# Banded attention on one core: PV on 32-row parts with VectorE's transposes, instead of TensorE transposes of P

## The chip, the cores and the metric

One Trainium2 core runs the whole program. The metric is the device time in microseconds (us) from one launch, median of three runs. TensorE does the matrix products, VectorE, ScalarE and GpSimd the elementwise work; GpSimd can't reach PSUM, the memory that TensorE writes. DMAs are issued from SyncE's queue (SP).

## The reference

```python
x = input                                   # (2, 128, 256, 256): batch, row, position, channel
g = group_norm(x, 32 groups, eps=1e-5)      # mean and variance over row, position and 8 channels
qkv = g @ w_in.T + b_in                     # for each of the 256 rows of 256 positions
q, k, v = split(qkv); 4 heads of 64
s = q @ k.T / 8;  s[|i - j| > 16] = -inf    # band of 33 keys
out = softmax(s) @ v
result = x + out @ w_out.T + b_out
```

## The kernel before, in words

Two rows of 256 positions make a *pair*, a ring of 512 tokens; 128 pairs are worked through in order. A first stage reads batch 0 and takes its statistics (TensorE transposes, VectorE bn_stats), then the weights are scaled by the inverse deviation and split into a high and a low part, so that three fp32r products stand for one fp32 product (`three`, line 423). Statistics of batch 1 are taken by VectorE during the pairs of batch 0 (`take_nats`, `gather`).

Each engine has its own written order of work (`step`, one for SP, PE, ACT, POOL and DVE), run once for each pair `t` and joined by semaphores alone. The bodies of two loops hold two pairs each; the first 8 pairs of batch 0, its last 8 and the last two pairs stand outside the loops. TensorE's order in a step is: scores of pair t, PV of pair t-1 (`weigh_v`), projections q, k, v of pair t+1, transposes of P of pair t (`turn_p`), output projection of pair t-1.

A query block has 32 queries and a window of 64 keys; 16 blocks and 4 heads make the score tile of 128 lanes (4 heads x 32 queries) by 16 x 64. `scores` (line 489) works on 64-row x 32-column parts of the array, 64 products for a pair; the profile shows each fp32 product as two records. The softmax is: mask, row maximum, subtraction (DVE), one Exp over 1024 columns (ACT, line 636), sum, reciprocal, division (DVE, lines 860 to 868), transposes of 128x128 on TensorE (line 521), and four copies of ScalarE into `probT` (line 645), which holds zeros where a key half is not the block's. `weigh_v` (line 524) contracts over 128 keys, so that v is needed at two alignments: `v_even`, and `v_odd`, shifted by 32 tokens by three DMAs from `v_even` (line 355). x is turned by VectorE (line 823), its high part rounded by ScalarE (line 602), its low part made by VectorE (line 813); GpSimd wraps 16 tokens (line 714) and adds the bias `b_out` to the residual (line 707), which waits until VectorE's division of the pair is done. PSUM has 4 banks `ring0` to `ring3`, two of `ps_s` and two of `ps_o`.

## Time and profile before

| what | value |
|---|---|
| median of 3 runs | 2165.36 us (2164.94 to 2166.28) |
| profiled execution | 2165.59 us, span of its trace 2163.8 us |
| granted TensorE clock, mean | 0.992 of 2.4 GHz |
| TensorE busy | 97% of the span |
| VectorE, ScalarE, GpSimd busy | 78%, 56%, 16% |
| DMA traffic | 338 MB, mean 156 GB/s |

The span runs from the first to the last instruction of the trace. A busy share is a mean over stages; TensorE's products are pipelined, so its records overlap and a busy engine need not be at its peak. The time that a series of products costs is read from the start of its first record to the start of the next series.

### The profile page before, as it was taken

Reading aid. Unit: us, or ns where it says so; the run is one execution under the profiler, and the core shown is the slowest. Engines: PE = TensorE matmul, PEld = TensorE weight load, DVE = VectorE, ACT = ScalarE, POOL = GpSimd, SP = SyncE. Lnnn points to the kernel's source line nnn. Section 1 sums busy time; section 2 is a strip of 40 time slices with the busy share of each in tenths; the row PEclk is TensorE's granted clock in tenths of the full one; section 3 lists DMA queues with packets and bytes.
Section 4 is the critical chain, followed back from the end, with each engine's and each line's share of the span. In section 5 each row is a group of like instructions: output and inputs, shape, how many; then the busy total and the mean of one; then the engine's idle time right before and its main releaser. Section 6 shows DMA issues by size and latency. Waiting matters only on the chain.

```text
span 2163.8 us, 85149 instructions
## 1 busy us (share of the span) xinstructions
PE 2097.5 (97%) x35344; PEld 1913.3 (88%) x35344; DVE 1696.4 (78%) x2728; ACT 1207.8 (56%) x1810; POOL 342.6 (16%) x262
## 2 busy tenths in 40 slices
PE   7699999999999999999999999999999999999997
PEld 7588899999999999998888999999999999999997
DVE  8889988888888888889786767767676777767675
ACT  0055565556656555655555555555655555665554
POOL 0011111111111111111111111111111111111111
PEclk9899999999999999999999999999999999999999
DMA  9957867767676666765444545445454544545442
GB/s 389 313 138 192 202 159 172 164 165 174 155 176 161 171 161 166 173 158 145 117 129 127 140 123 141 131 132 140 126 141 121 142 130 134 137 126 142 122 133 88
DMA packets 504542, 338.38 MB, mean 156 GB/s; under 512 B 282368, under 2 KB 483744, under 8 KB 500384
## 3 DMA queue, kind: packets, MB, share of 16 engines
q1 hardware_dynamic: 504480, 337.48, 59.0%
q8 instruction: 48, 0.79, 0.2%
q14 instruction: 14, 0.11, 0.0%
HBM read 203.18 MB, written 67.11 MB: 125 GB/s over the span
## 4 chain that ended last, share of the span: by engine, by line
PE 94%; DMA 3%; DVE 1%; issue 1%; ACT 1%; SPq 0%; DVEq 0%; ACTq 0%
PE ring L374 67%; PE ps_o L374 12%; PE ps_s L374 8%; PE ring L521 5%; DMA stat_x<-in_x 3%; PE ring L385 1%; ACT probT L645 0%; ACT xT L602 0%; DVE stat L782 0%; DVE stat_x L757 0%; DVE oT L845 0%; DVE stat_x L759 0%; DVE nat_sum L760 0%; SPq L290 0%; ACT L586 0%
## 5 line engine op out<-in xcount | busy, mean ns | idle before, releaser
L374 PE MATMUL ring<-xT,w_hi 128*128 128x512 f32 x2048 | 655.1, 401 | 11.4 <-DVE w_lo L808 7.6
L707 POOL TENSOR_TENSOR res<-res,b_out 128x1024 f32<-128x1024 f32 x128 | 310.2, 2424 | 1336.4 <-DMA res<-in_x 709.2
L374 PEld LDWEIGHTS ring<-xT,w_hi 128*128 128x128 f32 x2048 | 376.5, 189 | 99.3 <-DVE w_lo L808 7.6
L813 DVE SCALAR_TENSOR_TENSOR xT<-x_turn,neg_mean,xT 128x1024 fp32r<-128x1024 f32 x128 | 171.4, 1339 | 298.1 <-ACT xT L602 297.9
L374 PE MATMUL ring<-xT,w_lo 128*128 128x512 f32 x1024 | 404.8, 395 | 0.0
L654 ACT ACTIVATE oT<-ps_o,b_in 128x512 fp32r<-128x512 f32 x256 | 162.2, 685 | 426.6 <-PE ps_o L374 426.6
L374 PE MATMUL ring<-wo_hi,oT 128*128 128x256 f32 x2048 | 385.5, 283 | 2.2 <-DVE oT L845 2.2
L374 PE MATMUL ring<-w_hi,xT 128*128 128x256 f32 x2048 | 384.7, 281 | 0.0
L374 PEld LDWEIGHTS ring<-w_hi,xT 128*128 128x128 f32 x2048 | 323.3, 188 | 5.3
L374 PEld LDWEIGHTS ring<-wo_hi,oT 128*128 128x128 f32 x2048 | 321.4, 189 | 2.4 <-DVE oT L845 2.4
L645 ACT ACTIVATE probT<-ring 64x512 f32<-64x512 f32 x512 | 301.9, 590 | 13.4 <-PE ring L521 4.1
L374 PE MATMUL ring<-w_lo,xT 128*128 128x256 f32 x1024 | 288.5, 282 | 0.0
L374 PE MATMUL ring<-wo_lo,oT 128*128 128x256 f32 x1024 | 284.7, 278 | 0.0
L629 ACT ACTIVATE v_even<-ring 128x512 f32<-128x512 f32 x256 | 153.0, 598 | 198.1 <-PE ring L374 198.0
L610 ACT ACTIVATE k_sb<-ring,b_in 128x512 f32<-128x512 f32 x256 | 176.1, 689 | 140.1 <-PE ring L374 140.1
L374 PEld LDWEIGHTS ring<-xT,w_lo 128*128 128x128 f32 x1024 | 193.6, 189 | 44.2
L830 DVE TENSOR_TENSOR score<-ps_s,mask 128x1024 f32<-128x1024 f32 x128 | 156.6, 1224 | 88.6 <-PE ps_s L374 88.5
L602 ACT ACTIVATE xT<-x_turn,neg_mean 128x1024 fp32r<-128x1024 f32 x128 | 146.2, 1142 | 96.6 <-DVE x_turn L823 96.6
L374 PEld LDWEIGHTS ring<-w_lo,xT 128*128 128x128 f32 x1024 | 192.1, 188 | 5.6
L374 PEld LDWEIGHTS ring<-wo_lo,oT 128*128 128x128 f32 x1024 | 194.2, 190 | 0.0
L856 DVE TENSOR_TENSOR res<-ring,res 128x512 f32<-128x512 f32 x256 | 174.7, 686 | 22.7 <-PE ring L374 15.5
L374 PE MATMUL ps_s<-k_sb,q_sb 64*32 64x64 f32 x16384 | 190.6, 225 | 0.7 <-issue 0.7
(71 smaller groups left out, 2708.5 us busy)
## 6 DMA issues: line engine op xcount, KB each, us to landing
xr<-in_x SPq DMA_DIRECT2D x512, 128.0 KB, 3.6
res<-in_x SPq DMA_DIRECT2D x128, 512.0 KB, 4.5
out<-res SPq DMA_DIRECT2D x128, 512.0 KB, 3.4
v_odd<-v_even SPq DMA_DIRECT2D x128, 384.0 KB, 3.5
stat_x<-in_x SPq DMA_DIRECT2D x32, 1024.0 KB, 7.5
nat_x<-in_x SPq DMA_DIRECT2D x64, 512.0 KB, 5.5
v_odd<-v_even SPq DMA_DIRECT2D x128, 96.0 KB, 3.2
v_odd<-v_even SPq DMA_DIRECT2D x128, 32.0 KB, 3.1
```

The costliest lines, as they stand in the source:

```text
L374: return pe.matmul(o, l, r, start=start, stop=stop)
L385: last = pe.transpose(ring_bank[bank][:, P * j:P * (j + 1)], stat_x[:, n, 4 * u + j].rearrange("p (l k) -> p k l", k=KH)[:, k], unit[:])
L521: last = pe.transpose(ring_bank[2 + s][:, P * i:P * (i + 1)], prob[:, at:at + P], unit[:])
L602: act.activation(xT[:, pair.slot(2), 0, :, HALO:], x_turn[:], ACT.Identity, bias=neg_mean[b][:, 0:1]).then_inc(xhi_made, 1)
L610: act.activation(k_sb[:, m], ring_bank[2 + m][:], ACT.Identity, bias=b_in[:, KH + m:KH + m + 1]).then_inc(k_kept, 1)
L629: act.activation(v_even[:, half, 2 * u:2 * u + 2], ring_bank[u][:].rearrange("p (t c) -> p t c", c=C), ACT.Identity).then_inc(v_kept, 1)
L645: act.activation(probT[lanes, s, :, :, c], ring_bank[2 + s][lanes].rearrange("p (i h q) -> p i h q", h=HEADS, q=QB), ACT.Identity).then_in ...
L654: act.activation(oT[:, 0, k], ps_o[:, k], ACT.Identity, bias=b_in[:, 2 * KH + k:2 * KH + k + 1]).then_inc(ohi_made, 1)
L707: pool.tensor_tensor(res[:, at], res[:, at], b_out[:].unsqueeze(1).broadcast_to([P, TT, C]), ALU.add).then_inc(res_made, 1)
L813: dve.scalar_tensor_tensor(out=xT[:, pair.slot(2), 1, :, HALO:], in0=x_turn[:], scalar=neg_mean[b][:, 0:1], in1=xT[:, pair.slot(2), 0, :, ...
L830: dve.tensor_tensor(score[:], ps_s[:].rearrange("p s a b -> p (s a) b"), mask[:].rearrange("p (a b) -> p a b", b=KB), ALU.add).then_inc(s_ ...
L856: dve.tensor_tensor(y, ring_bank[u][:], y, ALU.add).then_inc(y_kept, 1)
```

## The change

Scores move to PSUM banks of the ring, and `ps_o` takes four banks. The first row of a pair uses copies of q and k whose lane halves are swapped by four DMAs (`swap_lanes`, before each pair's scores), so that head h's scores of both rows stand on lanes 32h to 32h+31. Scores have their sign turned (QSCALE negative, mask +1e30, minimum instead of maximum), so that 16 Exps of 64 columns take the minimum as bias and add up the sums themselves; subtraction and sum on VectorE go. VectorE turns the probabilities (two halves of 512 columns) and v (projected transposed, 1024 columns from PSUM) in 32x32 blocks, so that a head's keys stand on its 32 lanes. PV is 72 products on parts of 32 rows x 64 columns, accumulated where two key blocks meet. The transposes of P on TensorE, ScalarE's copies of P and of v and the DMAs of v go. Wider weights `w_out` are kept in two lane orders, and v's bias is carried into `b_out` once. x is centred in place by ScalarE, and GpSimd makes both its high and its low part (`split_x`). v is projected after the output projection. The residual on GpSimd no longer waits for the division.

```diff
-        v_even = sb("v_even", [P, 2, TT, C])
-        v_odd = sb("v_odd", [P, 2, TT, C])
+        q_swap = sb("q_swap", [P, KH, HB, QB])
+        k_swap = sb("k_swap", [P, KH, WINDOW])
+        v_sb = sb("v_sb", [P, 2, NB, D])
-        ring_bank = [psum(f"ring{i}", [P, RING]) for i in range(4)]
-        ps_s = psum("ps_s", [P, 2, HB, KB])
-        ps_o = psum("ps_o", [P, KH, RING])
+        ring = psum("ring", [P, 2 * KH, RING])
+        ps_o = psum("ps_o", [P, KH * TOGETHER, RING])
...
 @@ block.sync, step @@
                 load_res(t)
                 if exists(t + 1):
-                    move_v(t + 1)
+                    swap_lanes(t + 1)
+                next_nat(t, b)
                 if later(t - 1):
                     store(t - 1)
-                next_nat(t, b)
...
+            def swap_lanes(pair):
+                sp.wait_ge(q_kept, pair.counts(KH))
+                for c in range(2):
+                    sp.dma_start(q_swap[D * c:D * (c + 1)], q_sb[D * (1 - c):D * (2 - c), :, 0:HB]
+                                 ).then_inc(swapped, 16)
+                sp.wait_ge(k_kept, pair.counts(KH))
+                for c in range(2):
+                    sp.dma_start(k_swap[D * c:D * (c + 1)], k_sb[D * (1 - c):D * (2 - c), :, 0:WINDOW]
+                                 ).then_inc(swapped, 16)
...
@@ block.tensor @@
+            def project_v(pair, b):
+                weights_split(pair, b, 3)
+                for m in range(KH):
+                    pe.wait_ge(k_kept, pair.over(1) * KH + m + 1)
+                    last = turned_product(pair, b, KH * (1 - pair.slot(2)) + m, 2 * KH + m, slice(0, RING))
+                last.then_inc(v_done, 1)
...
             def scores(pair):
                 pe.wait_ge(k_kept, pair.counts(KH))
+                pe.wait_ge(swapped, pair.counts(SWAPS * 16))
...
+            def weigh_v(pair):
+                pe.wait_ge(p_turned, pair.counts(2))
+                pe.wait_ge(v_turned, pair.counts())
...
+                for m in list(range(0, HB + 1, 2)) + list(range(1, HB, 2)):
+                    first, end = max(m - 1, 0), min(m + 1, HB)
+                    for s in range(TOGETHER):
                         for h in range(HEADS):
+                            c = h % 2 if s else 1 - h % 2
+                            p0 = KB * (HB * s + m) - QB * (m > 0)
+                            lanes = slice(QB * h, QB * (h + 1))
+                            last = mm(ps_o[D * c:D * (c + 1), TOGETHER * (h // 2) + s, QB * first:QB * end],
+                                      v_sb[lanes, at, (HB * s + m) % NB], probT[lanes, p0:p0 + QB * (end - first)],
+                                      start=m == 0, stop=m == HB - 1)
...
@@ block.tensor, step @@
                     project_k(t + 1, batch_of(t + 1, b))
-                    project_v(t + 1, batch_of(t + 1, b))
                 average_lanes(t)
-                turn_p(t)
                 if later(t - 1):
                     project_out(t - 1)
+                if exists(t + 1):
+                    project_v(t + 1, batch_of(t + 1, b))
...
@@ block.scalar @@
+            def exponent(pair, s):
+                act.wait_ge(peak_found, pair.counts())
                 if later(pair - 1):
+                    act.wait_ge(p_turned, (pair - 1).over(1) * 2 + s + 1)
+                for n in range(HB * s, HB * (s + 1)):
+                    last = act.activation(prob[:, KB * n:KB * (n + 1)], score[:, n], ACT.Exp, bias=peak[:, n:n + 1],
+                                          scale=-1.0, accum_out=total[:, n:n + 1])
+                last.then_inc(exp_done, 1)
...
             def step(t, b):
                 if later(t - 1):
                     o_high(t - 1)
-                exponent(t)
+                exponent(t, 0)
                 if exists(t + 1):
                     keep_q(t + 1)
                     keep_k(t + 1)
-                    keep_v(t + 1)
+                if exists(t + 2):
+                    centre_x(t + 2, batch_of(t + 2, b))
...
+                exponent(t, 1)
...
@@ block.gpsimd, called for pair t + 2 ahead of residual(t) @@
+            def split_x(pair):
+                pool.wait_ge(x_centred, pair.counts())
...
+                pool.tensor_copy(xT[:, h, 0, :, HALO:], x_turn[:]).then_inc(xhi_made, 1)
+                pool.wait_ge(xhi_made, pair.counts())
+                pool.tensor_tensor(xT[:, h, 1, :, HALO:], x_turn[:], xT[:, h, 0, :, HALO:].bitcast(F32),
+                                   ALU.subtract).then_inc(xlo_made, 1)
...
@@ block.vector @@
+            def turn_v(pair):
+                dve.wait_ge(v_done, pair.counts())
...
+                dve.transpose(v_sb[:, pair.slot(2)].rearrange("p n (e d) -> p e n d", e=KH),
+                              ring[:, bank_set(1 - pair.slot(2))].rearrange("p e (n j) -> p e n j", j=QB)
+                              ).then_inc(v_turned, 1)
...
+            def divide_exps(pair, s):
+                dve.wait_ge(exp_done, pair.over(1) * 2 + s + 1)
+                blocks = slice(HB * s, HB * (s + 1))
+                dve.reciprocal(total[:, blocks], total[:, blocks]).then_inc(total_inverted, 1)
...
+                dve.tensor_tensor(p, p, total[:, blocks].unsqueeze(2).broadcast_to([P, HB, KB]),
                                   ALU.mult).then_inc(p_made, 1)
...
+                dve.transpose(probT[:, cols], prob[:, cols]).then_inc(p_turned, 1)
...
             def step(t, b):
+                turn_v(t)
                 mask_scores(t)
                 find_peaks(t)
-                shift_scores(t)
+                if exists(t + 2):
+                    turn_x(t + 2)
                 if later(t - 1):
                     o_low(t - 1)
-                sum_exps(t)
-                divide_exps(t)
-                if exists(t + 2):
-                    turn_x(t + 2)
+                divide_exps(t, 0)
                 take_nats(t, b)
                 gather(t)
-                if exists(t + 2):
-                    x_low(t + 2, batch_of(t + 2, b))
                 if later(t - 1):
                     keep_y(t - 1)
+                divide_exps(t, 1)
```

## Rows read from the trace of the kernel before

**Rows 1.** page, busy time by engine; the chain that ended last by line
```profile
PE 2097.5 (97%) x35344; PEld 1913.3 (88%) x35344; DVE 1696.4 (78%) x2728; ACT 1207.8 (56%) x1810; POOL 342.6 (16%) x262
...
PE ring L374 67%; PE ps_o L374 12%; PE ps_s L374 8%; PE ring L521 5%; DMA stat_x<-in_x 3%; PE ring L385 1%; ACT probT L645 0%; ACT xT L602 0%; DVE stat L782 0%; DVE stat_x L757 0%; DVE oT L845 0%; DVE stat_x L759 0%; DVE nat_sum L760 0%; SPq L290 0%; ACT L586 0%
```

**Rows 2.** windows: us, then each engine's busy us, clock, DMA share, GB/s
```profile
600.00:800.00 200.00, 199.33 (x3472) 182.27 (x3472) 169.93 (x361) 119.16 (x179) 34.36 (x26) 1.00 0.69 165
...
1400.00:1600.00 200.00, 199.23 (x3351) 181.90 (x3357) 143.01 (x153) 119.95 (x180) 34.54 (x26) 1.00 0.49 132
```

**Rows 3.** TensorE timeline of one pair: start us, us, line, operation, count
```profile
1505.18 1.49 PE L374 MATMUL ps_s<-k_sb,q_sb 64*32 64x64 f32 x128
...
1506.69 1.15 PE L374 MATMUL ps_o<-probT,v_even 128*64 128x64 f32 x32
...
1508.70 0.73 PE L374 MATMUL ring<-xT,w_hi 128*128 128x512 f32 x2
...
1514.36 0.28 PE L374 MATMUL ring<-w_hi,xT 128*128 128x256 f32 x1
...
1517.20 1.03 PE L521 MATMUL ring<-unit,prob 128*128 128x128 f32 x8
...
1517.99 0.36 PE L374 MATMUL ring<-wo_hi,oT 128*128 128x256 f32 x1
...
1520.91 1.49 PE L374 MATMUL ps_s<-k_sb,q_sb 64*32 64x64 f32 x128
```

**Rows 4.** ScalarE by group: busy us, mean ns of one | idle before
```profile
L602 ACT ACTIVATE xT<-x_turn,neg_mean 128x1024 fp32r<-128x1024 f32 x128 | 146.2, 1142 | 96.6 <-DVE x_turn L823 96.6
...
L589 ACT ACTIVATE scrap<-b_in 128x1 f32<-128x1 f32 x2 | 0.4, 204 | 0.0
```

**Rows 5.** timeline of ScalarE in the same pair
```profile
1510.47 1.06 ACT L636 ACTIVATE prob<-score 128x1024 f32<-128x1024 f32 x1 [0.40 <-DVE score L839]
...
1511.44 1.25 ACT L618 ACTIVATE q_sb<-ring,bq 128x512 f32<-128x512 f32 x2
```

**Rows 6.** groups of VectorE, 1400 to 1600 us
```profile
L823 DVE STREAM_TRANSPOSE x_turn<-xr 128x1024 f32<-128x1024 f32 x13 | 16.1, 1237 | 0.0
...
L868 DVE TENSOR_TENSOR prob<-prob,total 128x1024 f32<-128x1024 f32 x13 | 15.9, 1224 | 0.4
...
L830 DVE TENSOR_TENSOR score<-ps_s,mask 128x1024 f32<-128x1024 f32 x12 | 14.7, 1225 | 9.2 <-PE ps_s L374 9.2
...
L863 DVE RECIPROCAL total<-total 128x16 f32<-128x16 f32 x13 | 3.3, 253 | 0.5
...
L856 DVE TENSOR_TENSOR res<-ring,res 128x512 f32<-128x512 f32 x25 | 17.2, 687 | 0.8
```

**Rows 7.** groups of GpSimd over the span
```profile
L707 POOL TENSOR_TENSOR res<-res,b_out 128x1024 f32<-128x1024 f32 x128 | 310.2, 2424 | 1336.4 <-DMA res<-in_x 709.2 <-DVE prob L868 627.2
...
L714 POOL CAST xT<-xT 128x64 fp32r<-128x64 f32 x128 | 30.4, 237 | 467.9 <-DVE xT L813 467.9
...
L699 POOL MEMSET probT<- 128x2048 f32 x1 | 1.8, 1808 | 0.0
```

**Rows 8.** timeline at 177 us; then line 813, ns min/median/max
```profile
177.75 2.39 POOL L707 TENSOR_TENSOR res<-res,b_out 128x1024 f32<-128x1024 f32 x1 [11.54 <-DMA res<-in_x]
...
177.91 3.31 DVE L813 SCALAR_TENSOR_TENSOR xT<-x_turn,neg_mean,xT 128x1024 fp32r<-128x1024 f32 x1
...
L813 DVE SCALAR_TENSOR_TENSOR xT<-x_turn,neg_mean,xT x128: 1243/1285/3306, 102.0 to 2118.1; 128x1024 fp32r<-128x1024 f32 x128
```

**Rows 9.** a DMA issue in the timeline; DMA issues, KB each, us to landing
```profile
1502.90 0.59 SPq L362 DMA_DIRECT2D v_odd<-v_even  x1
...
v_odd<-v_even SPq DMA_DIRECT2D x13, 96.0 KB, 3.2
```

**Rows 10.** timeline: the first scores; chain of waits: the last scores
```profile
117.60 1.49 PE L374 MATMUL ps_s<-k_sb,q_sb 64*32 64x64 f32 x128
...
2135.63 1.43 PE ps_s L374 x91
```

More of the change, by code:

```diff
@@ L18 @@
 EPS = 1e-5
-MASKED = -1e30
+MASKED = 1e30
 QB = 32
@@ L26 @@
 CHUNK = 4
-def block_order(ring):
-    return [(q0, q0) for half in range(2) for q0 in range(QB * half, ring, KB)]
 def constants(seq):
@@ L37, in constants @@
     mask = np.full((P, ring // QB, KB), MASKED, np.float32)
-    for blk, (q0, k0) in enumerate(block_order(ring)):
-        q = (q0 + np.arange(QB)) % ring
-        k = (k0 - BAND + np.arange(KB)) % ring
+    for n in range(ring // QB):
+        q = QB * n + np.arange(QB)
+        k = (QB * n - BAND + np.arange(KB)) % ring
         keep = (np.abs(q[:, None] - k[None, :]) <= BAND) & (q[:, None] // seq == k[None, :] // seq)
-        mask[:, blk][np.tile(keep, (HEADS, 1))] = 0.0
+        mask[:, n][np.tile(keep, (HEADS, 1))] = 0.0
     unit = np.eye(P, dtype=np.float32)
@@ L210, in banded_attention @@
         v_done = sem("v_done")
-        v_kept = sem("v_kept")
-        v_moved = [sem(f"v_moved{i}") for i in range(2)]
+        v_turned = sem("v_turned")
+        swapped = sem("swapped")
         s_done = sem("s_done")
@@ L384, in turn_chunk @@
                     for j in range(4):
-                        last = pe.transpose(ring_bank[bank][:, P * j:P * (j + 1)],
+                        last = pe.transpose(ring[:, bank, P * j:P * (j + 1)],
                                             stat_x[:, n, 4 * u + j].rearrange("p (l k) -> p k l", k=KH)[:, k], unit[:])
@@ L405, in average_groups, with carry_bias @@
                 last.then_inc(fin_pe, 1)
+            def carry_bias():
+                pe.wait_ge(late_in, 16 * LATE)
+                for k in range(KH):
+                    last = mm(ps_o[:, 0, 0:C],
+                              b_in[:, 2 * KH + k:2 * KH + k + 1].broadcast_to([P, P]), w_out[:, 1, k],
+                              start=k == 0, stop=k == KH - 1)
+                last.then_inc(bias_carried, 1)
             def average_lanes(t):
                 if at_step(t, MEET):
-                    pe.wait_ge(s_masked, t.counts())
+                    pe.wait_ge(olo_made, (t - 1).counts())
                     pe.wait_ge(fin_dve, SUMMED)
@@ L489, in scores @@
             def scores(pair):
-                pe.wait_ge(q_kept, pair.counts(Q_OPS))
                 pe.wait_ge(k_kept, pair.counts(KH))
+                pe.wait_ge(swapped, pair.counts(SWAPS * 16))
+                if later(pair - 2):
+                    pe.wait_ge(y_kept, (pair - 2).counts())
+                else:
+                    pe.wait_ge(q_kept, pair.counts(KH))
+                stand_alone(pe, pe_idle, pair)
+                at = pair.slot(2)
+                for n in range(HB):
+                    for s, (q, k) in enumerate(((q_swap, k_swap), (q_sb, k_sb))):
+                        for h in range(HEADS):
+                            half = h % 2 if s else 1 - h % 2
+                            lanes = slice(D * half, D * (half + 1))
+                            blk = HB * s + n
+                            o = ring[QB * h:QB * (h + 1), KH * at + s].rearrange("p (n k) -> p n k", k=KB)
+                            last = mm(o[:, n], q[lanes, h // 2, blk], window(k[lanes, h // 2], QB * blk, KB))
@@ L509, in scores @@
-                last.then_inc(s_done, 1)
-            def turn_p(pair):
-                pe.wait_ge(p_made, pair.counts())
-                for s in range(2):
-                    if exists(pair + 1):
-                        pe.wait_ge(k_kept, (pair + 1).over(1) * KH + s + 1)
-                    else:
-                        pe.wait_ge(p_kept, pair.over(1) * P_OPS)
-                    for i in range(TT):
-                        at = HB * KB * s + P * i
-                        last = pe.transpose(ring_bank[2 + s][:, P * i:P * (i + 1)], prob[:, at:at + P], unit[:])
-                    last.then_inc(p_turned, 1)
@@ L524, in weigh_v @@
[L524 to L539 removed]
+                at = pair.slot(2)
@@ L888, in _ @@
             dve.wait_ge(late_in, 16 * LATE)
-            for k in range(KH):
+            dve.wait_ge(bias_carried, 1)
+            turn_x(Pair(1))
+            dve.tensor_tensor(b_out[:], ps_o[:, 0, 0:C], b_out[:], ALU.add).then_inc(bias_added, 1)
+            for k in range(TOGETHER):
                 dve.wait_ge(wo_high_made, k + 1)
```

286 lines of the change are left out of this document (101 added, 185 removed).

## The prediction, made before the changed kernel was run

> **What bounds the kernel now.** I read the page first: TensorE is busy for 97% of the span, and the chain that ended last runs over its lines alone but for a few per cent [rows 1]. A busy TensorE can still wait inside its records, so the second view is the windows, one in each batch: 199.3 of 200 us busy, the granted clock 1.00 (the level of 2.4 GHz), and the same for both batches although VectorE has 27 us more work in the first [rows 2]. So no other engine paces the loop. The third view is TensorE's timeline of one pair [rows 3], read from start to start: scores 1506.69 - 1505.18 = 1.51 us, PV 2.01, q and k 5.66, v 2.84, transposes of P 0.79, output projection 2.92; sum 15.73, and the next scores follow without a gap. From the first scores to the last are 127 periods, (2135.63 - 117.60) / 127 = 15.89 on average [rows 10]; the 0.16 over the steady pair comes from the pairs with extra statistics, and I leave it as it is. What the change makes of the time is therefore 127 times the new period less 15.73, if TensorE still sets it, and the other engines' own ring of waits if it does not.
>
> **TensorE, part by part.** Removed: the transposes, 0.79. v is projected in 12 products of 512 columns instead of 24 of 256; q and k show 24 such products in 5.66, so 12 cost 2.83, against 2.84: nothing. Scores keep count and part size, 1.51. PV: 9 key blocks x 2 rows x 4 heads = 72 products, two records each as in the scores (64 products, 128 records), so 144 records in place of 64. The trace has no 32x64 part. Dear end: PV of before, 2.01 / 64 = 31.4 ns a record, 4.52 us. Cheap end: that rate with eight parts side by side instead of two, 7.9 ns, 1.13 us. I take the scores' rate, 1.51 / 128 = 11.8 ns, since they too run on eight parts: 1.70 us. Sum: 1.51 + 1.70 + 5.66 + 2.92 + 2.83 = 14.62 (ends 14.05 and 17.44), 1.1 less than now.
>
> A rule of the Trainium skill speaks against this: TensorEngine Tiling (Array Packing), section Instruction Overhead, has each matmul cost about 60 cycles however few its columns. By it, as an estimate, 144 records would take 3.6 us at 2.4 GHz and PV would get dearer. The scores' 11.8 ns a record [rows 3] is half of that, so for packed parts the trace does not bear it out; its outcome is the third rival.
>
> **The softmax ring.** Exp is now 16 instructions, eight before q and k are kept and eight after x is centred; the pair's second division can't start before the last of them, and the next pair's VectorE work (turn v, mask, minimum) is queued behind that division, and the next Exp behind the minimum. That is a ring over ScalarE and VectorE, and its length is a period that no TensorE saving can beat.
> - One Exp of 64 columns, e: a column costs (1060 - 204) / 1023 = 0.84 ns if the 1.06 us of 1024 columns is set against the 204 ns of one [rows 4, 5], so 54 ns. Issue: two q copies of 512 columns take 1.25 us where one is about 0.68, so the second starts 0.57 after the first: 0.57 - 0.43 = 0.14 beyond its columns [rows 5]. That makes 0.20. The trace shows no reading out of a sum: at least nothing, at most another small instruction of 204 ns without overlap, and if the Exps did not overlap either 0.35 more in all. So e lies between 0.20 and 0.55; I take 0.30, half of a small instruction for the sum.
> - Ring: 16e; q and k kept 4 x 0.57 = 2.3; centring 1024 columns 1.14, of which 1.0 before the next may start [rows 4]; a handover 0.1; reciprocal of 8 about 0.2, product of 512 columns 0.69, turn of 512 columns 0.69, with gaps 1.7; turn of v 1.25, mask 1.25, minimum 1.25 [rows 6]. Sum 8.85 + 16e = 13.65.
> - The lock. GpSimd now splits x, and while it reads, a VectorE instruction with two inputs in SBUF stands still: line 813 takes 1285 ns, but 3306 when line 707 starts 0.16 before it, and ends 1 us after that one [rows 8]. The division's product is such an instruction; mask, output and low part of o take one input from PSUM. GpSimd starts when x is centred: a copy of 1024 columns (between the cast's 0.24 and line 707's 2.42; by the memset's 0.79 ns a column 1.0), then the difference, 2.42 like line 707 [rows 7]. The difference ends 8e + 7.0 after the ring's start, the product wants to begin at 16e + 3.65, so it waits 3.35 - 8e = 0.95 us, each pair. The ring becomes 12.2 + 8e = 14.6.
>
> The page ScalarE: Activation LUTs of the Trainium skill, section What ACT_TABLE_LOAD costs, gives 280 ns + 0.833 ns a column with a pointer bias, 93 of it overlapped. By it, as an estimate, an Exp is 0.24 without its sum, and with my 0.10 for the sum the ring would be 14.9 us, and the time 2064.
>
> TensorE's 14.62 and the ring's 14.6 are alike, and two that wait for each other lose a little: I take 14.7.
>
> **Waits that I cost at nothing, and their cover.** The swap DMAs stand on SP behind the x and residual loads of the step, which wait for things long past; each issue holds SP for 0.6 us and lands 3.2 after its start [rows 9]. From k kept, scores are ready 0.6 + 3.2 = 3.8 later, against output and v projection, 5.75 after k's last product, of which keeping k takes 0.8: 1.1 us of cover. The full circle is scores 1.5, PV 1.7, o's high part 1.2, eight Exps 2.4, keeping 2.4, swap 3.8: 13.1 with handovers. Behind the swaps on SP wait batch 1's statistics loads and the store, due a step later. The output projection waits for q kept, which is 0.6 us ahead. GpSimd's work is 1.0 + 2.42 + 0.24 + 2.42 = 6.1 us a pair of 14.7; the residual is needed half a period later. VectorE's sum falls by some 1.0 us a pair: off go two passes of 1.2 and x's low part of 1.3, on come v's turn of 1.24 and the turn of P of 1.4. VectorE's statistics in batch 0 fall between the two divisions, where it would wait for y. v's bias, the wider weights and the halved scaling are paid once.
>
> **Sum.** 127 x (14.7 - 15.73) = -131 us. Ahead of the first pair the swaps (3.8) are not covered, and GpSimd's split of x holds up the weights' scaling: +4, between 0 and 8. Behind the last scores (28 us) the 16 Exps of 4.8 stand against one of 1.06, two passes of 1.2, the transposes and the four copies: 0, give or take 4. From the profiled execution's 2165.6 (its span and 1.8 around it; the median of the runs is 0.2 lower): 2038 us.
>
> **Rivals.**
> 1. TensorE alone is late, the ring is not: the product slips ahead of GpSimd's difference or the sum is free (13.65 or less), and PV runs at 7.9 ns. Period 14.05: -213 + 4, 1956 us. For it: TensorE has set every steady pair so far. Against it: the product meets the difference for any e under 0.42.
> 2. The swaps land late. In batch 0 the DMAs are 69% busy [rows 2]; if a swap takes 5.5 us instead of 3.2, cover gone, the period is about 15.2: 2102 us. Against it: the moves of v that it replaces land in 3.2 us, at the same place in the step.
> 3. PV's records cost what they cost before, 31.4 ns: 17.44 a pair, 127 x 1.71 = +217, 2387 us. For it only that the weights have 64 columns as then, and the scores' 32. The rule of the Trainium skill's TensorEngine Tiling (Array Packing), Instruction Overhead, would come out on this side.
> 4. The other side: Exp with its sum is dear. Place: the ring on ScalarE and VectorE. Price 16e. From e = 0.43 on, 8.85 + 16e is over 15.73 and the kernel is slower, however much TensorE saves: at 0.46, 16.2 us a pair, 2230; at the dear end of 0.55, 17.65, 2413, and a product that then meets GpSimd's residual makes it worse. For it: an instruction that no row shows. Against it: it needs a read-out as long as a whole small instruction that overlaps with nothing.
>
> **How the numbers follow.** Forecast 0.44, its own range 1990 to 2100 (e from 0.24 to 0.36, PV from 1.2 to 2.2 us); rival 1 0.18, rival 2 0.13, rival 3 0.06, rival 4 0.19. The predicted time is the forecast's, 2038. The range of 1960 to 2240 leaves out rival 3, half of rival 4 and the low edge of rival 1, under 2 in 10. A difference of 0.2% (4 us) is about what can be told from none here. Faster: forecast, rivals 1 and 2, 0.75, and the cheapest of rival 4 near its turning point, of which 0.03 is the same and 0.01 faster; slower: the rest of rival 4 and rival 3, 0.21.
>
> **What would show it.** In the profile after: no records of a transpose on TensorE in the loop; PV's 144 records start to end in 1.7 us; an Exp every 0.30 us; the division's second product stretched from 0.69 to about 1.6 us with GpSimd's difference across it, and the first one not; TensorE idle for some tenths ahead of PV, released by the turn of P. Wrong would be: TensorE waiting for the swaps ahead of the scores (rival 2), PV over 2.5 us (rival 3), Exps over 0.43 apart (rival 4), or a product that is not stretched.

## The result, and the profile after

| kernel | median us | range | runs | span profiled | mean granted clock |
|---|---|---|---|---|---|
| before | 2165.82 | 2164.94 to 2167.10 | 4 | 2163.8 | 0.992 |
| after | 2132.11 | 2124.00 to 2139.84 | 4 | 2131.0 | 0.966 |

The ratio is 0.9843, 95% interval 0.9806 to 0.9881: 34 us faster, where 127 were forecast. The sign is right and the time lies in the range, but three quarters of the gain are missing. The first thing to read is the page of the kernel after, the busy time by engine and the chain by line, against [rows 1]:

```profile
PE 1970.1 (92%) x43028; PEld 1691.4 (79%) x43028; DVE 1629.7 (76%) x2735; ACT 1268.0 (60%) x4882; POOL 804.0 (38%) x517
...
PE 52%; ACT 20%; DVE 16%; issue 6%; ACTq 0%; DVEq 0%
PE ring L380 45%; ACT prob L623 12%; PE ps_o L380 7%; DVE prob L844 4%; DVE peak L814 3%; DVE v_sb L821 3%; DVE score L809 3%; ACT x_turn L599 3%; ACT q_sb L614 3%; ACT k_sb L606 2%; DVE probT L850 2%; DVE total L841 1%; ACTq L621 0%; DVE res L835 0%; DVE stat_x L741 0%
```

TensorE is no longer busy all the time, and the chain now runs through Exp, the division and the minimum, as the softmax ring said. But 6% of it, some 130 us, is "issue": time in which an engine stood still and no semaphore explains why. Before it was 1%, in the chain by engine, which [rows 1] leaves out:

```profile
PE 94%; DMA 3%; DVE 1%; issue 1%; ACT 1%; SPq 0%; DVEq 0%; ACTq 0%
```

About half of the 130 us are short hand-overs in the loops (3.8% of the chain from 1400 to 1600 us). Ahead of the first loop, from 120 to 310 us, "issue" is 20.8% of the chain.

**The loops came out as forecast.** TensorE around one pair of the second loop, to be set against [rows 3]; start, duration, operation, count, and the idle time ahead of it:

```profile
1491.42 0.26 PE L380 MATMUL ring<-k_swap,q_swap 64*32 64x64 f32 x4
...
1493.27 1.74 PE L380 MATMUL ps_o<-probT,v_sb 32*64 32x32 f32 x144 [0.36 <-DVE probT L850]
1494.93 0.73 PE L380 MATMUL ring<-xT,w_hi 128*128 128x512 f32 x2
...
1506.17 0.26 PE L380 MATMUL ring<-k_swap,q_swap 64*32 64x64 f32 x4
```

From scores to scores is 1506.17 - 1491.42 = 14.75 us (over the looped pairs 14.77), and PV takes 1494.93 - 1493.27 = 1.66. TensorE waits 0.36 for the turn of P. The engines that hold it up, to be set against [rows 5 to 8]: two Exps with the reading of their sums on ScalarE; the second division of one pair and the first of the next on VectorE; GpSimd's copy and difference.

```profile
1502.72 0.34 ACT L623 ACTIVATE prob<-score,peak 128x64 f32<-128x64 f32 x1
1502.95 0.20 ACT L623 ACTIVATION_READ_ACCUMULATOR prob<-score,peak 128x1 f32 x1
1503.05 0.34 ACT L623 ACTIVATE prob<-score,peak 128x64 f32<-128x64 f32 x1
...
1505.75 1.40 DVE L844 TENSOR_TENSOR prob<-prob,total 128x512 f32<-128x512 f32 x1
...
1514.54 0.69 DVE L844 TENSOR_TENSOR prob<-prob,total 128x512 f32<-128x512 f32 x1
...
1503.07 1.04 POOL L688 CAST xT<-x_turn 128x1024 fp32r<-128x1024 f32 x1 [8.27 <-ACT x_turn L599]
1504.19 2.41 POOL L690 TENSOR_TENSOR xT<-x_turn,xT 128x1024 fp32r<-128x1024 f32 x1
```

An Exp comes every 0.33 us (1502.72, 1503.05). GpSimd's difference runs from 1504.19 to 1506.60; the product that begins inside it at 1505.75 takes 1.40, the one with nothing beside it 0.69.

**The written-out pairs did not.** The first scores start at 119.85, the last at 2100.83 (before: [rows 10]):

```profile
119.85 0.26 PE L380 MATMUL ring<-k_swap,q_swap 64*32 64x64 f32 x4 [1.12 <-issue]
...
2100.83 0.26 PE L380 MATMUL ring<-k_swap,q_swap 64*32 64x64 f32 x4
```

That is (2100.83 - 119.85) / 127 = 15.60 a pair, 0.83 over the steady pair, together 105 us; before it was 0.16, together 20. From the starts of the scores, one pair after the other, counted from 0: pair 0 takes 13.9 us, pair 1 24.8, pairs 2 to 9 take 19.9 to 20.9, pairs 56 to 65 take 17.0 to 23.0, pair 126 18.3, all others 14.5 to 14.8. The slow ones are the pairs whose code stands outside the loops, and the first turn of each loop. In the kernel before the same pairs take 15.6 to 17.5, but for pair 0 (12.6) and one of 20.8. The waits of TensorE, whole run, of before and of after (waited for: us in total, times, longest):

```profile
PE ps_o L374 <- issue: 10.2, 12, 1.4
```

```profile
PE ps_o L380 <- issue: 59.6, 23, 4.3
PE ps_o L380 <- DVE probT L850: 43.7, 109, 3.0
...
PE ring L380 <- issue: 7.4, 3, 5.2
```

The wait for P (0.4 in each of the looped pairs) was in the forecast; 23 stops of PV on nothing were not. One of them, at 160 us, between the first scores of its pair and of the next, with SyncE's issues beside it:

```profile
158.61 0.26 PE L380 MATMUL ring<-k_swap,q_swap 64*32 64x64 f32 x4
...
160.02 0.74 PE L380 MATMUL ps_o<-probT,v_sb 32*64 32x32 f32 x46
164.60 1.78 PE L380 MATMUL ps_o<-probT,v_sb 32*64 32x64 f32 x98 [3.84 <-issue]
166.31 1.22 PE L380 MATMUL ring<-xT,w_hi 128*128 128x512 f32 x2
...
179.28 0.26 PE L380 MATMUL ring<-k_swap,q_swap 64*32 64x64 f32 x4
...
157.27 0.64 SPq L359 DMA_DIRECT2D out<-res  x1
157.97 4.43 SPq L313 DMA_DIRECT2D xr<-in_x  x4
```

After 46 of 144 records of PV, whose operands were all there, TensorE stands for 3.84 us. The first two q products behind it take 1.22 instead of 0.73. The windows say why (us, then busy time, clock, DMA share, GB/s): two of loops, to be set against [rows 2], one of the written-out start, and three of this stop and what follows it.

```profile
600.00:800.00 200.00, 194.72 (x4610) 167.24 (x4609) 174.00 (x375) 130.63 (x512) 87.44 (x56) 1.00 0.71 182
1400.00:1600.00 200.00, 194.73 (x4608) 167.15 (x4607) 148.18 (x164) 130.20 (x508) 87.10 (x56) 1.00 0.59 146
230.00:400.00 170.00, 152.05 (x3318) 129.55 (x3317) 131.73 (x326) 97.48 (x377) 62.85 (x40) 0.94 0.63 162
160.00:166.00 6.00, 2.16 (x148) 2.00 (x144) 4.45 (x4) 0.00 (x0) 1.52 (x1) 0.78 0.96 240
164.00:170.00 6.00, 5.40 (x107) 4.51 (x107) 1.71 (x2) 3.58 (x18) 0.00 (x0) 0.50 0.38 103
166.00:174.00 8.00, 8.00 (x54) 6.42 (x41) 5.03 (x23) 5.72 (x21) 0.00 (x0) 0.74 0.22 66
```

With TensorE's stop its granted clock falls to the level of 1.2 GHz for some microseconds, 0.50 from 164 to 170 us; the mean from 166 to 174 us is 0.74. So this pair costs 20.67 us (158.61 to 179.28), 5.92 over the steady one: 4.63 more from PV to q (166.31 - 160.02 against 1.66), 1.73 more in the products behind it, and 0.44 less ahead of PV, where nothing is waited for now.

What ends a stop is in the trace of the DMAs. The queue q8, of the kind "instruction", moves packets of 16,384 bytes, 48 of them before and 58 after (q14, of the same kind, moves a few smaller ones). One starts at 162.25, takes 0.92, and 1.43 us after its end PV goes on; in the next pairs it starts at 183.07 and 202.90, and TensorE goes on at 185.61 and 205.28. Each of the 23 stops of PV has such a packet 2.2 to 2.8 us ahead of the record that ends it, and so has each of the 12 before (2.2 to 2.6). From the end of this stop on, from one stop's end to the next, TensorE works off 768, 512, 768, 768, 512, 768, 512 and 256 instructions (weight loads, products and the waits of its queue), all multiples of 256. If a packet is such a block, it has 64 bytes for each, as an estimate. I read this as TensorE running out of instructions. In the loops it does not run out: from 400 to 1000 us the queues of the DMAs are

```profile
q1 hardware_dynamic: 192197, 106.82, 69.8%
```

and no packet of q8 is among them, though the data queue is busier there than on average (61.1%).

### The profile page after: what moved, and what is told of

It is laid out like the page before. It is cut to its first block, busy times and chain, and to the rows that moved or that the text cites. A ratio compares the mean times of both kernels' runs of the same rounds, so it can differ in the third digit from the quotient of the medians.

```text
span 2131.0 us, 102847 instructions
## 1 busy us (share of the span) xinstructions
PE 1970.1 (92%) x43028; PEld 1691.4 (79%) x43028; DVE 1629.7 (76%) x2735; ACT 1268.0 (60%) x4882; POOL 804.0 (38%) x517
## 3 DMA queue, kind: packets, MB, share of 16 engines
q1 hardware_dynamic: 551872, 341.94, 61.1%
## 4 chain that ended last, share of the span: by engine, by line
PE 52%; ACT 20%; DVE 16%; issue 6%; ACTq 0%; DVEq 0%
PE ring L380 45%; ACT prob L623 12%; PE ps_o L380 7%; DVE prob L844 4%; DVE peak L814 3%; DVE v_sb L821 3%; DVE score L809 3%; ACT x_turn L599 3%; ACT q_sb L614 3%; ACT k_sb L606 2%; DVE probT L850 2%; DVE total L841 1%; ACTq L621 0%; DVE res L835 0%; DVE stat_x L741 0%
## 5 line engine op out<-in xcount | busy, mean ns | idle before, releaser
L380 PE MATMUL ring<-xT,w_hi 128*128 128x512 f32 x3072 | 994.7, 406 | 10.7 <-DVE w_lo L794 9.3
L623 ACT ACTIVATE prob<-score,peak 128x64 f32<-128x64 f32 x2048 | 682.9, 340 | 71.2 <-DVE peak L814 71.2
L380 PEld LDWEIGHTS ring<-xT,w_hi 128*128 128x128 f32 x3072 | 573.8, 193 | 136.6 <-DVE w_lo L794 9.4
L380 PE MATMUL ring<-xT,w_lo 128*128 128x512 f32 x1536 | 616.5, 401 | 0.0
L623 ACT ACTIVATION_READ_ACCUMULATOR prob<-score,peak 128x1 f32 x2048 | 394.0, 192 | 0.0
L380 PE MATMUL ps_o<-probT,v_sb 32*64 32x64 f32 (+1 forms) x18432 | 235.9, 239 | 103.7 <-issue 59.6
L380 PEld LDWEIGHTS ring<-wo_hi,oT 128*128 128x128 f32 x2048 | 321.7, 190 | 10.2 <-DVE oT L827 5.1
L380 PEld LDWEIGHTS ps_o<-probT,v_sb 32*64 32x64 f32 x18432 | 217.6, 135 | 123.6 <-issue 117.0
L690 POOL TENSOR_TENSOR xT<-x_turn,xT 128x1024 fp32r<-128x1024 f32 x128 | 310.5, 2425 | 10.3
L844 DVE TENSOR_TENSOR prob<-prob,total 128x512 f32<-128x512 f32 x256 | 263.2, 1028 | 8.8
L380 PE MATMUL ring<-k_sb,q_sb 64*32 64x64 f32 x8192 | 187.6, 226 | 5.2 <-issue 5.2
```

Source lines behind the costliest of these rows:

```text
L380: return pe.matmul(o, l, r, start=start, stop=stop)
L623: last = act.activation(prob[:, KB * n:KB * (n + 1)], score[:, n], ACT.Exp, bias=peak[:, n:n + 1], scale=-1.0, accum_out=total[:, n:n + 1])
L690: pool.tensor_tensor(xT[:, h, 1, :, HALO:], x_turn[:], xT[:, h, 0, :, HALO:].bitcast(F32), ALU.subtract).then_inc(xlo_made, 1)
L844: dve.tensor_tensor(p, p, total[:, blocks].unsqueeze(2).broadcast_to([P, HB, KB]), ALU.mult).then_inc(p_made, 1)
```

## The experiments

All times are medians; "before" is the kernel before in the same series, 2161.7 to 2165.7.

| run | median us | range | ratio to before, 95% | stops of PV on issue: us, times |
|---|---|---|---|---|
| 1 eight more pairs written out | 2159.39 | 2151.66 to 2171.18 | 0.9968 (0.9953 to 0.9983) | 79.5, 31 |
| 2 light statistics | 2133.75 | 2126.63 to 2144.09 | 0.9871 (0.9842 to 0.9900) | 57.5, 23 |
| 3 thin PV | 2094.29 | 2094.10 to 2096.34 | 0.9676 (0.9659 to 0.9692) | 36.0, 13 |
| 4 difference behind the product | 2089.59 | 2085.40 to 2091.88 | 0.9655 (0.9638 to 0.9671) | 58.1, 23 |
| 5 early loop | 2110.84 | 2108.84 to 2112.32 | 0.9751 (0.9735 to 0.9768) | 35.0, 16 |
| 6 runs 4 and 5 together | 2066.70 | 2062.47 to 2071.77 | 0.9548 (0.9528 to 0.9569) | 38.1, 16 |
| 7 before, eight more written out | 2167.55 | 2166.35 to 2171.42 | 1.0015 (1.0005 to 1.0024) | 15.4, 17 |
| 8 x loads behind PV | 2118.03 | 2110.26 to 2122.44 | 0.9778 (0.9752 to 0.9804) | 50.7, 23 |
| 9 q between scores and PV | 2125.48 | 2122.56 to 2126.62 | 0.9814 (0.9798 to 0.9831) | 19.9, 12 |
| 10 runs 4, 5, 9 together | 2084.72 | 2084.09 to 2085.57 | 0.9628 (0.9612 to 0.9644) | 16.9, 6 |
| 11 runs 4, 5, 8 together | 2057.20 | 2053.08 to 2060.18 | 0.9516 (0.9499 to 0.9533) | 30.3, 16 |
| 12 quiet queues | 2116.07 | 2113.70 to 2119.59 | 0.9778 (0.9762 to 0.9794) | 32.4, 22 |

Theory A: in code that is written out, TensorE uses up instructions faster than they are brought. Theory B: the pairs are slow for the statistics that VectorE takes in them, as the prediction had it for the kernel before.

**1. Eight more pairs written out.** The same work, taken from the second loop.

```diff
-    LOOP1, LOOP1_END = HALF, PAIRS - BODY
+    LOOP1, LOOP1_END = HALF, PAIRS - BODY - 8
```

> The kernel after with 8 more pairs (118 to 125) written out behind the second loop instead of inside it; the work is the same. Theory A (instruction supply: in written-out steps TensorE stands still inside PV, where nothing is waited for, until its next instructions have been fetched): each of the 8 pairs takes 18 to 20.5 us instead of 14.77, each with a stop of 2.5 to 4.5 us inside its PV records; +26 to +46 us over 2132, about 2168. Theory B (the slow pairs come from the statistics of batch 1 that VectorE takes in them, or from the order of the other engines there): these 8 pairs have no statistics, no change, 2132 within 8.

27 us more than the kernel after, 3.4 a pair, at A's lower bound. Pairs 118 to 125, of batch 1 and with no statistics at all, now take 16.5 to 20.0 us, with stops of mostly 1.9 to 2.9 us, and the stops of PV go from 59.6 us to 79.5. B can't explain that.

**2. Light statistics.** Two of 16 bn_stats for each channel half of a chunk in the first eight pairs; the rest are left out, and their places are set to zero.

```diff
...
-                    for g in range(HG):
+                    for g in range(2 if t.turn is None and t.fixed < EARLY else HG):
```

> The kernel after with only 2 of 16 bn_stats of each statistics unit taken in the first 8 pairs (statistics of batch 1 are incomplete, so batch 1's result is not the reference's). VectorE's extra work there falls from 4.1 to about 0.5 us a pair. Theory A (instruction supply): the first pairs stay at 19 to 20.5 us with their stop inside PV, 2132 within 10. Theory B (VectorE's extra statistics): the first 8 to 11 pairs fall to about 15 us, -40 to -60, about 2085.

The time is that of the kernel after (2132.11) and pairs 2 to 9 still take 19.0 to 20.6 us. B falls. The kernel after says the same: in its pairs 56 to 65 VectorE takes no bn_stats, and they take 17.0 to 23.0 us.

**3. Thin PV.** In the written-out steps the odd key blocks are not multiplied, 80 records instead of 144.

```diff
+                odd = [] if pair.turn is None else list(range(1, HB, 2))
-                for m in list(range(0, HB + 1, 2)) + list(range(1, HB, 2)):
+                for m in list(range(0, HB + 1, 2)) + odd:
...
```

> The kernel after with the four odd key blocks left out of PV in the written-out steps alone (half of the keys are missing there): 80 PV records instead of 144, so that scores and PV together have 208 records, near the 192 of the kernel before. Theory A (instruction supply, a buffer that runs dry where many short products follow each other): the stop inside PV falls from about 4 us to 1.3 or less, as in the kernel before, the clock no longer halves, and the written-out pairs fall from 20 to about 15.5 to 16.5: -70 to -100 us, about 2045. Theory B (VectorE's statistics): the pairs stay at 19 to 20 us, 2132 less 22 x 0.7 = 2117.

38 us less, of which some 13 are the work left out (18 pairs at 64 x 11.5 ns). The stops of PV fall from 59.6 us to 36.0. In pairs 4 to 8 they are as long as in the kernel after (3.8 to 4.4 us) and stand elsewhere, one behind the second q product. The expectation was too high: fewer short instructions went with fewer stops, 13 of PV in place of 23, but not with short ones.

**4. The difference behind the product.** GpSimd's difference waits until the second product of the division is done.

```diff
                 pool.wait_ge(xhi_made, pair.counts())
+                pool.wait_ge(p_made, behind.counts(2))
...
                 pool.tensor_tensor(xT[:, h, 1, :, HALO:], x_turn[:], xT[:, h, 0, :, HALO:].bitcast(F32),
...
```

> The kernel after with GpSimd's difference of x waiting until VectorE's second division product of the pair is done, so that the two no longer meet; everything is computed. Theory R (ring: the product's wait for GpSimd, 1.40 instead of 0.69 us, is what keeps TensorE idle for 0.60 us ahead of each PV): both products take 0.69 us, the idle time ahead of PV goes, the steady period falls from 14.77 to about 14.2, -0.57 x 105 = -60, about 2072. Rival (TensorE, or the turn of x that now gets its buffer later, sets the period anyway): 14.6 to 14.8, 2115 to 2132.

The rows of GpSimd and VectorE in a looped pair:

```profile
1502.99 0.69 DVE L847 TENSOR_TENSOR prob<-prob,total 128x512 f32<-128x512 f32 x1
...
1503.86 2.40 POOL L693 TENSOR_TENSOR xT<-x_turn,xT 128x1024 fp32r<-128x1024 f32 x1 [2.51 <-DVE prob L847]
```

The product is 0.69 again, the period 14.37 instead of 14.77, and the wait for P goes from 43.7 us in all to 4.8. That is about 0.4 x 106 looped pairs = 42 us, all that was measured (42.5). 0.7 us came off the product and only 0.4 off the pair, since TensorE then sets the period: the 14.39 that is left of 14.75 without its wait. The stops are the same (58.1): the two losses are independent.

**5. The early loop.** Pairs 2 to 7 are taken into the first loop, and five chunks of statistics, ten with each channel half counted, are taken in pairs 0 and 1.

```diff
-    LOOP0, LOOP0_END = EARLY, HALF - EARLY
+    LOOP0, LOOP0_END = 2, HALF - EARLY
...
-            if t.turn is None and t.fixed < EARLY:
-                return [(t.fixed, 0), (t.fixed, 1)]
+            if t.turn is None and t.fixed < LOOP0:
+                return [(c, k) for c in ((0, 1, 2), (3, 4))[t.fixed] for k in range(KH)]
...
```

> The changed kernel with pairs 2 to 7 taken from the written-out code into the first loop; the work is the same, except that the ten statistics chunks of the first eight pairs now stand in pairs 0 and 1 and in the loop. Theory A (TensorE runs out of instructions in code that is written out, because a new block of instructions comes late): pairs 3 to 7 take 14.8 to 15.5 instead of 20 to 21, so 25 to 35 us less than the changed kernel, 2097 to 2107; pairs 0 and 1 some us longer for their added statistics. Theory C (the pairs at the start are slow for what they do with the transfers and the clock, wherever their code stands): no pair gains more than 1 us, 2128 to 2140.

From pair 4 on a pair takes 14.5 to 14.8, statistics chunk and all, and the stops fall from 59.6 us in 23 to 35.0 in 16. Theory C is out. The gain is 21 us and not 25 to 35, because pair 1, behind the five chunks that pairs 0 and 1 now hold and their loads, takes 36.6 us in place of 24.8.

**6. Both.**

> The early loop of the experiment beside it together with GpSimd's difference held until the second division's product is done. If the two gains are independent, as theory A says (one is in the written-out pairs, the other in the looped ones), they add up: 43 us for the second and 25 to 35 for the first, 2055 to 2066. If a pair inside the loop with statistics chunks is held by the chunks and not by the meeting (rival), the sum falls short: 2070 to 2085.

65.4 us less than the kernel after; the single gains are 42.5 and 21.3. They add up.

**7. The kernel before with eight more pairs written out**, the edit of the first run.

> The kernel before with eight more pairs of the second batch written out in place of the loop, the counterpart of the changed kernel with the same edit, which lost 27 us. Theory A with the size that the trace of before shows (stops of 0.8 to 1.3 us in its written-out pairs, against about 4): 5 to 12 us more than before, 2171 to 2178. If writing a pair out costs the same whatever the kernel (rival), the loss is 25 us or more, 2190 and above.

3 us more than before (1 to 5), less than either expectation, with stops of 15.4 us in place of 10.2. The same edit costs the kernel after 27. Writing out costs little where TensorE takes long over its instructions: scores and PV of before are 384 weight loads and products in 3.5 us [rows 3], 110 a us; after it is 544 in 3.15 (1.49 + 1.66), 173 a us. The two kernels differ in more than that rate; runs 3 and 9 change it within one kernel.

**8. The loads of x behind PV.** In the written-out pairs alone.

```diff
                 if exists(t + 3):
+                    if t.turn is None and later(t - 1):
+                        sp.wait_ge(o_done, (t - 1).counts())
                     load_x(t + 3)
```

> The changed kernel, in its written-out pairs only: SyncE starts the four loads of x not as soon as the store is issued but after PV of that step is done. Theory A2 (the 16,384-byte fetch of TensorE's next instructions comes late because it stands behind the store and the four loads, which start just then): the stops inside PV shrink from about 4 to 2 us or less and the clock falls less, 20 to 50 us less than the changed kernel, 2082 to 2112. Theory A1 (the fetch is late by itself, because TensorE uses up 256 instructions in 1.4 us and the fetch is asked for too late, whatever else moves): the stops stay at 3.5 us or more and the time within 10 us of the changed kernel, 2122 to 2142.

14 us less: between the two theories. The same stop as in the trace above, and the DMA queues from 157 to 159.5 us:

```profile
156.99 0.74 PE L382 MATMUL ps_o<-probT,v_sb 32*64 32x32 f32 x46
161.38 1.78 PE L382 MATMUL ps_o<-probT,v_sb 32*64 32x64 f32 x98 [3.65 <-issue]
```

```profile
q1 hardware_dynamic: 1024, 0.74, 91.1%
q8 instruction: 1, 0.02, 2.3%
```

The packet of instructions starts at 159.20, 1.47 us after TensorE has come to a stop (161.38 - 3.65 = 157.73). The loads of x are gone from the time of the stop, but statistics loads and the store keep the DMAs 91% busy there all the same, so the run did not yet tell A1 from A2. In pairs 59 to 62, which have no statistics loads, the stops are 1.9 to 2.2 us now, and 2.1 to 2.9 in the kernel after.

**9. q between scores and PV.** In the written-out pairs alone.

```diff
                 scores(t)
+                if t.turn is None and exists(t + 1):
+                    project_q(t + 1, batch_of(t + 1, b))
                 if later(t - 1):
                     weigh_v(t - 1)
                 if exists(t + 1):
-                    project_q(t + 1, batch_of(t + 1, b))
+                    if t.turn is not None:
+                        project_q(t + 1, batch_of(t + 1, b))
```

> The changed kernel, in its written-out pairs only: TensorE computes the q products of the next pair between scores and PV instead of behind PV. The number of instructions is the same, but the run of 544 short ones (256 of the scores in 1.3 us, 288 of PV in 1.5 us) is broken by 2.65 us in which only 24 are used. Theory A1 (a block of 256 instructions is used up faster than the next can be brought): the stops of over 1.5 us, 88 us together in the changed kernel, fall to 30 to 50, and the time by 30 to 60 us, to 2072 to 2102. Rival D (written-out code stops once a pair, whatever its order): the stops move but keep their sum within 15 us, and the time stays at 2120 to 2145. Were the later ScalarE copy of O to delay the exponentials, pairs would be 1 to 2 us longer without stops, and some 20 to 30 us of the gain would be lost.

TensorE's waits, and the window of the start (the kernel after has 0.86 there):

```profile
PE ring L380 <- DVE v_sb L824: 22.1, 15, 1.9
PE ring L380 <- ACT q_sb L617: 21.2, 15, 1.5
PE ps_o L380 <- issue: 19.9, 12, 5.2
```

```profile
150.00:300.00 150.00, 117.56 (x2625) 96.27 (x2624) 108.74 (x330) 72.52 (x285) 52.00 (x32) 0.96 0.64 169
```

The stops of PV fall from 59.6 us to 19.9, as A1 said, and D falls by them (the time alone would fit it). But the order puts two waits in their place: q for the turn of v, which frees its banks (22.1), and the output projection for the keeping of q, now queued behind the later copy of O (21.2). So 39.7 us of stops went and 43.3 us of waits came. The 7 us between the medians can't be told from none: the times of the kernel after run from 2124.0 to 2139.8. Two waits that I had not looked for ate the gain. The 88 us of the expectation is not what the trace shows: the stops of over 1.5 us are 61 us in the kernel after, and 18 here.

**10. With runs 4 and 5.**

> The same order of q and PV in the written-out pairs, together with the early loop and with GpSimd's difference held until the second division's product is done. By theory A1 the 16 written-out pairs that are left gain 1.5 to 3 us each on top of the 2067 of the other two edits: 2020 to 2045. By rival D nothing is gained: 2060 to 2075.

18 us slower than run 6, outside both expectations. The two edits collide: GpSimd's difference is late by design, and q is wanted early.

```profile
PE ring L380 <- POOL xT L700: 33.6, 11, 13.2
```

**11. Runs 4, 5 and 8 together.**

> Three edits together: the early loop, GpSimd's difference held until the second division's product is done, and in the written-out pairs the loads of x behind PV. The loads' edit alone gained 14 us with 22 written-out pairs and two first turns of a loop; here 6 fewer are written out, so if its gain goes by the written-out pair (theory A, the fetch held up by the burst) it is 8 to 12 us on top of the 2067 of the other two: 2054 to 2060. If its gain came from the pairs at the start alone, with their statistics loads in the same burst (rival), nothing is left of it: 2062 to 2072.

9.5 us less than run 6 (7 by the ratios to before, each in its own series), within A's bounds by the first figure, and the fastest kernel of all: 75 us under the one after and 105 under the one before. Its traces speak against the rival: pairs 56 to 65 take 186 us where run 6 has 201, and pairs 0 to 3 take 90 in both. The 22 pairs of the expectation are the 18 that are written out and the four of the loops' first turns.

**12. Quiet queues.** As run 8, and in pairs 2 to 7 the store and the statistics loads also wait for PV.

```diff
...
+                if held:
+                    store(t - 2)
...
                 load_x(t + 3)
+                if held:
+                    next_nat(t - 1, b)
...
```

> The kernel with the loads of x behind PV in the written-out pairs (2118 us), and in pairs 2 to 7 the store and the statistics loads as well: there SyncE starts no transfer of data between the keys' swap and the end of PV, so that no data moves while scores and PV use up instructions. Theory A2 in its strict form (the fetch of the next 16,384 bytes is late because it stands behind data): the stops of pairs 2 to 7 fall from 3.4 to 3.9 us to 2 us or less, and these six pairs gain 10 to 20 us together, 2098 to 2108. Theory A1 (the fetch is late however quiet the queues are): the stops stay at 3 us or more, and the time within 6 us of 2118. Should the residual or the statistics now come too late, the pairs would get longer with waits that name them, which the trace tells apart.

The first quiet stop, from 157.69 to 159.69, and all that the DMAs did from 157.4 to 159.6:

```profile
156.95 0.74 PE L389 MATMUL ps_o<-probT,v_sb 32*64 32x32 f32 x46
159.69 1.79 PE L389 MATMUL ps_o<-probT,v_sb 32*64 32x64 f32 x98 [2.00 <-issue]
```

```profile
DMA packets 1, 0.02 MB, mean 7 GB/s; under 512 B 0, under 2 KB 0, under 8 KB 0
## 3 DMA queue, kind: packets, MB, share of 16 engines
q8 instruction: 1, 0.02, 2.6%
```

With no data in the way the packet starts at 157.43, 0.26 us ahead of the stop, and not 1.47 us behind its start as in run 8, and the stop is 2.0 us instead of 3.65. So both theories hold a part: with data in the queues the fetch came 1.7 us later, and with none this stop still took 2 us. All stops of PV fall from 50.7 us to 32.4, but this one alone is a clean test: in each of the five held pairs behind it TensorE also stands 1.9 to 4.3 us for the keys ahead of the scores, so that their stops of 1.1 us or less can't be put down to quiet queues alone. The time did not follow (2116 against 2118, as A1 had it; pairs 2 to 7 take 20 to 21.7 us). The keys' swap now stands behind the bunched loads:

```profile
PE ring L389 <- DMA k_swap<-k_sb: 18.5, 6, 4.3
```

These runs agree on one number: from the start of the packet to the next record of TensorE are 2.2 to 2.5 us in the stops shown (after: 162.25 to 164.60, 202.90 to 205.28; run 8: 159.20 to 161.38; run 12: 157.43 to 159.69; before: 180.84 to 183.28, below). What differs is the lead that the packet has over the moment at which TensorE stands still: 1.7 us before, where TensorE goes slowly and stops for 0.73 us; 0.3 in run 12; 1.5 us too late in the kernel after. The stop is the one number less the other.

```profile
183.28 1.03 PE L374 MATMUL ps_o<-probT,v_odd 128*64 128x64 f32 x26 [0.73 <-issue]
```

## Why the prediction was wrong

**The step that failed** is the one about the average pair: "the 0.16 over the steady pair comes from the pairs with extra statistics, and I leave it as it is". Its cause was wrong, and so it did not stay as it was: 0.83 in place of 0.16 is 127 x 0.67 = 85 us of the 94 that are missing. What took its place is TensorE's instructions coming late in written-out code (runs 1 and 5), with a slower clock behind the stops. The trace of before had the sign of it: 12 stops of PV on issue, all in pairs that are written out or a loop's first turn, and extra statistics without any loss. Pairs 2 to 7 have the same 32 bn_stats each, 6.6 to 6.8 us; pairs 2 and 7 have no stop and take 15.65 us, pairs 3 to 6 have one each and take 16.5 to 16.9. Pairs 2 and 3 of before, with the stop of pair 3:

```profile
147.64 1.49 PE L374 MATMUL ps_s<-k_sb,q_sb 64*32 64x64 f32 x128
...
163.29 1.49 PE L374 MATMUL ps_s<-k_sb,q_sb 64*32 64x64 f32 x128
...
167.19 0.45 PE L374 MATMUL ps_o<-probT,v_odd 128*64 128x64 f32 x7 [0.58 <-issue]
...
179.76 1.49 PE L374 MATMUL ps_s<-k_sb,q_sb 64*32 64x64 f32 x128
```

The 0.16 is itself a little high: the looped pairs of before take 15.76 on average, not the 15.73 of the one pair read, which leaves 0.13. A period 0.07 longer than forecast makes 9, the ends of the run nothing. I multiplied one steady pair by 127, though 18 of them are not in a loop, and asked of the new records what each takes, not who brings them.

**What was right.**
- The ring and the lock. Period forecast 14.7, measured 14.77. Exps are 0.33 apart (forecast 0.30): the read-out of 0.20 lies half beside its own Exp and half beside the next (1502.95 to 1503.15). With 0.33 the forecast's own formulas give a ring of 12.2 + 8e = 14.8 and a wait of 3.35 - 8e = 0.71, so 1.40 for the product, and 1.40 is what it takes. Run 4 shows that this meeting sets the period: without it, 14.37.
- TensorE's sum. Forecast 14.62, measured 14.75 - 0.36 = 14.39; PV 1.66 (forecast 1.70), or 11.5 ns a record. So TensorE has 0.4 us to spare, and the ring alone sets the period; that the two are alike, from which the 14.7 came, was not so, and the 0.07 between 14.7 and 14.77 is in part luck.
- The ends. The first scores start 2.3 us later, and what follows the last ones takes 30.2 us instead of 28.2: +4 in all, as forecast, but half of it behind the last scores.

The Trainium skill's page TensorEngine Tiling (Array Packing), section Instruction Overhead, with about 60 cycles for each matmul, would give PV some 3.6 us, as an estimate; the trace has 1.66, and the measurement decides. By the Trainium skill's page ScalarE: Activation LUTs, section What ACT_TABLE_LOAD costs, the estimate of 0.24 for an Exp, with my 0.10 for the sum, came to 0.34; the trace agrees with that sum, at 0.33, and shows no Exp without its sum.

**The rivals.** TensorE alone (14.05): no, the lock was there; with it removed TensorE sets 14.37. Late swaps: no row of the kernel after waits for them; run 12 made them late, at 18.5 us for six pairs. PV at 31.4 ns: no. A dear Exp: no, 0.33 is under the turning point of 0.43. None of the four held the cause, which was no wait between engines at all.

**What stays open.** What asks for a packet of instructions, and how long ahead, no row shows; nor why the stops of about 4 us are those of the first ten pairs alone, beyond the statistics loads that run 12 moved. That the loss goes with written-out code is shown in time (runs 1 and 5). That the stops go with the unbroken run of short instructions is shown within one kernel by runs 3 and 9, in time by run 3 alone, and run 7 agrees; for data in the queues run 8 shows some time, and run 12 one clean stop. How the 105 us divide can be read from the trace of the kernel after: 65 are idle time of TensorE beyond that of the looped pairs, and 40 are more busy time. TensorE was busy at the lower clock for 89 us of these pairs; if its products lose there what the two q products lose (1.22 against 0.73), that is 36 us, as an estimate, so that most of the 40 are the clock.

## What to carry to other kernels

Don't multiply a steady pair by the number of pairs without reading the others: list the starts of all of them, and where some are slower, find the wait (here "issue", 10.2 us) before calling it unchanged. A change that turns few long instructions into many short ones has a supply to be costed, in code that is not in a loop: 173 instructions a us were too many here, 110 nearly not. And a removed stop is worth what is late next: runs 9 and 12 took away 40 and 18 us of stops (12 against run 8) and gave them back as waits.

## What the runs showed of the hardware

- Each stop of PV on issue, 23 after and 12 before, ends 2.2 to 2.8 us behind the start of a packet of 16,384 bytes on a DMA queue of the kind "instruction". Beside a store and loads of x and statistics the packet starts 1.1 to 1.8 us after TensorE has come to a stop (pairs 2 to 8 of the kernel after); in the one stop without data in the queues, 0.3 us ahead of it (run 12). A loop, once it has turned, shows none: there is no such packet from 312 to 1004 us, and no stop on issue from 500 to 700.
- A stop of TensorE of 2 to 4 us is mostly followed by a granted clock at the lower level: 0.74 over the 8 us behind one, with two q products at 1.22 us instead of 0.73. Two stops in the kernel after, 2.5 us at 1066 and 2.4 at 1125, were not. The clock of 150 to 300 us was 0.86 in the kernel after and 0.96 in run 9, where the stops were mostly shorter waits.
- The sum of an Exp over 64 columns has a record of its own, 0.20 us, which lies beside Exps: Exp records of 0.34 start every 0.33.
- A VectorE product with both inputs in SBUF takes 1.40 us beside GpSimd's difference and 0.69 without; here the product was slowed and GpSimd was not (2.41 and 2.40).
